# Two expert layers around an attention layer: four places for the first gathered rows, the last expert weights and the query weights loaded later, other orders of shared tiles and weighted sums

### What is the reference?

```python
def ffn(x):                                        # x: 1024 x 512
    scores = softmax(x @ router_w + router_b) + router_bias
    # 2 of 4 groups by their best score, then 2 of 16 experts within these
    gate = top2_of_kept_groups(scores)             # 1024 x 16, two entries a row
    for e in range(16):
        h = silu(x @ w1[e] + b1[e]) * (x @ w2[e] + b2[e])
        y += gate[:, e] * (h @ w3[e] + b3[e])
    z = (silu(x @ sw1 + sb1) * (x @ sw2 + sb2)) @ sw3 + sb3
    return y + z

x = x + 0.5 * ffn(layernorm(x))
x = x + attention(layernorm(x))                    # 4 x 256 tokens, 32 heads of 16, one key/value head, causal, ALiBi
x = x + 0.5 * ffn(layernorm(x))
```

### What was edited?

Jobs 2 and 3 get buffers of their own (the half of `turns2` that the expert layers leave unused), so the first four gathers need no wait. The last group of expert weights is issued only once these four gathers have landed. The query weights `wq` are issued behind the first four result tiles, no longer when the last job's `up` is done. Several shared steps and weighted sums change places: in the first layer `shared_down(4)` stands ahead of the jobs, in the second `shared_down(5)` behind them; `shared_down(7)` of the first layer stands behind the turns of the first attention tiles; in the second layer the second half of `shared_up(1)` and its activation stand behind the turns and copies of tiles 6 and 7.

```diff
+        xg_first = turns2[:, SHARED // P * DIM:].rearrange("p (c d) -> p c d", d=DIM)
...
-        def z_bank(f, t):
-            return PS_HT if (f, t) == (0, 4) else PS_Y + t % 2
+        def z_bank(t):
+            return PS_HT if t == 7 else PS_Y + t % 2
... (ffn_sp)
                 for e in range(0, E, EG):
+                    if e + EG == E:
+                        for j in range(4):
+                            nc.sync.wait_ge(sem(f"xg0_{j}"), 16)
...
-            if f == 0:
-                jobs = nc.sync.to_reg(2 * rest + 5)
-                nc.sync.wait_ge(sem("gu0"), jobs)
-                nc.sync.dma_start(wq, ...).then_inc(sem("wqkv_in"), 16)
...
             y_rows(range(4))
+            if f == 0:
+                nc.sync.dma_start(wq, ...).then_inc(sem("wqkv_in"), 16)
... (ffn_pool)
             def gather(j):
-                if j >= 2:
-                    pool.wait_ge(sem(f"xgt{f}"), j - 1)
-                pool.indirect_dma_start(xg[:, j % 2, :], ...).then_inc(sem(f"xg{f}_{j % 2}"), 16)
+                if j >= 4:
+                    pool.wait_ge(sem(f"xgt{f}"), j - 3 if j < 6 else j - 1)
+                place, n = (xg_first[:, j - 2, :], j) if j in (2, 3) else (xg[:, j % 2, :], j % 2)
+                pool.indirect_dma_start(place, ...).then_inc(sem(f"xg{f}_{n}"), 16)
... (ffn_act)
             if f == 1:
-                for t in range(EARLY):
-                    shared_silu(t)
+                shared_silu(0)
             for t in range(NT) if f == 0 else LN[1][-1]:
                 ...
+            if f == 1:
+                shared_silu(1)
... (ffn_dve)
                 ln_stats(1, BATCH - 1)
-                shared_h(0)
                 for t in LN[1][-1]:
                     ln_rows(1, t)
+                shared_h(0)
                 shared_h(1)
...
             biases_x(1)
-            if f == 1:
-                shared_x(4)
-                shared_x(5)
             biases_x(2)
+            shared_x(4)
... (behind the jobs)
-            if f == 0:
-                shared_x(4)
-                shared_x(5)
+            shared_x(5)
             shared_h(6)
             if f == 1:
-                shared_h(7)
                 for t in range(2):
                     pairs_x(t)
+                shared_h(7)
+                for t in range(2, 5):
+                    pairs_x(t)
                 shared_x(6)
-                for t in range(2, 6):
-                    pairs_x(t)
+                pairs_x(5)
                 shared_x(7)
... (att_dve)
             pairs_x(0)
-            shared_h(7)
             pairs_x(1)
             att_stats(0)
+            shared_h(7)
+            att_norm(0)
             shared_x(6)
+            pairs_x(2)
             shared_x(7)
-            att_norm(0)
-            pairs_x(2)
             pairs_x(3)
... (ffn_pe)
                 for t in LN[1][-1]:
                     xn_turn(f, t)
+                shared_up(1, 1, (1,))
...
             biases((0, 1))
-            if f == 1:
-                shared_down(4)
+            shared_down(4)
             ...
-            if f == 1:
-                shared_down(5)
             biases((2,))
             job_biases()
... (behind the jobs)
             pe.wait_ge(sem(f"h{f}"), 2 * rest + 5)
-            if f == 0:
-                shared_down(4)
-                pe.wait_ge(sem(f"y_sb{f}"), 2 * rest + 4)
-                shared_down(5)
+            pe.wait_ge(sem(f"y_sb{f}"), 2 * rest + 4)
+            shared_down(5)
             shared_up(f, 6)
             shared_up(f, 7)
             pe.wait_ge(sem(f"y_sb{f}"), 2 * rest + 5)
             shared_down(6)
-            shared_down(7)
+            return shared_down
... (att_pe)
-            pe.wait_ge(sem("s_x"), NT)
+            pe.wait_ge(sem("s_x"), NT - 2)
...
+                    if b == 0 and c == 2:
+                        pe.wait_ge(sem("s_x"), NT)
...
             for t in range(QT):
                 xa_turn(0, t)
+            shared_down(NT - 1)
             pe.wait_ge(sem("wqkv_in"), 32)
...
-            for t in range(EARLY):
-                shared_up(1, t)
+            shared_up(1, 0)
+            shared_up(1, 1, (0,))
```

More of the change, by code:

```diff
@@ L348, in ffn_sp @@
             outs = nc.sync.to_reg(16 * rest + 32)
-            if f == 0:
-                jobs = nc.sync.to_reg(2 * rest + 5)
-                nc.sync.wait_ge(sem("gu0"), jobs)
-                nc.sync.dma_start(wq, wqkv_in[:, 0:DIM].rearrange("(c p) n -> p c n", p=P)).then_inc(sem("wqkv_in"), 16)
             nc.sync.wait_ge(sem(f"y_out{f}_1"), outs)
@@ L360, in ffn_sp @@
             y_rows(range(4))
+            if f == 0:
+                nc.sync.dma_start(wq, wqkv_in[:, 0:DIM].rearrange("(c p) n -> p c n", p=P)).then_inc(sem("wqkv_in"), 16)
             nc.sync.wait_ge(sem("s_gu"), NT * f + NT)
@@ L515, in gather @@
             def gather(j):
-                if j >= 2:
-                    pool.wait_ge(sem(f"xgt{f}"), j - 1)
-                pool.indirect_dma_start(xg[:, j % 2, :], None, xn_dram,
-                                        bass.IndirectOffsetOnAxis(ap=listu[:, j:j + 1], axis=0)).then_inc(sem(f"xg{f}_{j % 2}"), 16)
+                if j >= 4:
+                    pool.wait_ge(sem(f"xgt{f}"), j - 3 if j < 6 else j - 1)
+                place, n = (xg_first[:, j - 2, :], j) if j in (2, 3) else (xg[:, j % 2, :], j % 2)
+                pool.indirect_dma_start(place, None, xn_dram,
+                                        bass.IndirectOffsetOnAxis(ap=listu[:, j:j + 1], axis=0)).then_inc(sem(f"xg{f}_{n}"), 16)
             def scatter(rows, buf, done):
@@ L1002, in shared_x @@
                 dve.wait_ge(sem("s_z"), NT * f + t + 1)
-                dve.scalar_tensor_tensor(out=x[:, t, :], in0=ps[:, z_bank(f, t), :], scalar=0.5, in1=x[:, t, :],
+                dve.scalar_tensor_tensor(out=x[:, t, :], in0=ps[:, z_bank(t), :], scalar=0.5, in1=x[:, t, :],
                                          op0=ALU.mult, op1=ALU.add).then_inc(sem("s_x"), 1)
@@ L1308, in xn_turn, with shared_up @@
             ins.then_inc(sem("xt"), 1)
-        def shared_up(f, t):
+        def shared_up(f, t, parts=(0, 1)):
             pe = nc.tensor
@@ L1314, in shared_up @@
                 pe.wait_ge(sem("s_h"), NT * f + t - 1)
-            for part in range(2):
+            for part in parts:
                 cols = slice(part * SHARED + half * P, part * SHARED + half * P + P)
@@ L1319, in shared_up @@
                     ins = pe.matmul(o, sw12[:, c, cols], xnT[:, 2 * pair:2 * pair + 2, c, :], start=(c == 0), stop=(c == KC - 1))
-            ins.then_inc(sem("s_gu"), 1)
+            if 1 in parts:
+                ins.then_inc(sem("s_gu"), 1)
         def ffn_pe(f):
@@ L1357, in shared_down @@
                 for c in range(SHARED // P):
-                    ins = pe.matmul(ps[:, z_bank(f, t), :], hidden[t // 2 % 2][:, c, t % 2 * P:(t % 2 + 1) * P], sw3s[:, c, :],
+                    ins = pe.matmul(ps[:, z_bank(t), :], hidden[t // 2 % 2][:, c, t % 2 * P:(t % 2 + 1) * P], sw3s[:, c, :],
                                     start=(c == 0), stop=(c == SHARED // P - 1 and not own))
@@ L1361, in shared_down @@
                     pe.wait_ge(sem("gateT"), 2 * f + 2)
-                    ins = pe.matmul(ps[:, z_bank(f, t), :], gateT[:, t, :], e3x[:], start=False, stop=True)
+                    ins = pe.matmul(ps[:, z_bank(t), :], gateT[:, t, :], e3x[:], start=False, stop=True)
                 ins.then_inc(sem("s_z"), 1)
@@ L1435, in turn @@
             def turn(j, par, n):
-                pe.wait_ge(sem(f"xg{f}_{par}"), n)
+                first = type(j) is int and j in (2, 3)
+                pe.wait_ge(sem(f"xg{f}_{j if first else par}"), n)
+                rows = xg_first if first else xg
                 for c in range(KC):
-                    ins = pe.transpose(ps[:, PS_XT + par, c * P:(c + 1) * P], xg[:, par, c * P:(c + 1) * P], ident)
+                    ins = pe.transpose(ps[:, PS_XT + par, c * P:(c + 1) * P], rows[:, par, c * P:(c + 1) * P], ident)
                 ins.then_inc(sem(f"xgt{f}"), 1)
@@ L1467, in ffn_pe @@
             up(0, 0)
-            turn(2, 0, 32)
+            turn(2, 0, 16)
             up(1, 1)
-            pe.wait_ge(sem("s_x"), NT * f + FIRST - 2 * (1 - f))
+            pe.wait_ge(sem("s_x"), NT * f + FIRST - 1)
             down(0, 0, expert(0))
-            turn(3, 1, 32)
+            turn(3, 1, 16)
             up(2, 0, 1)
             down(1, 1, expert(1))
-            turn(4, 0, 48)
+            turn(4, 0, 32)
             up(3, 1, 2)
@@ L1482, in ffn_pe @@
                 e3 = expert(2 * i + 3)
-                turn(2 * i + 5, 1, 16 * i + 48)
+                turn(2 * i + 5, 1, 16 * i + 32)
                 up(2 * i + 4, 0, 2 * i + 3)
@@ L1486, in ffn_pe @@
                 e4 = expert(2 * i + 4)
-                turn(2 * i + 6, 0, 16 * i + 64)
+                turn(2 * i + 6, 0, 16 * i + 48)
                 up(2 * i + 5, 1, 2 * i + 4)
@@ L1502, in ffn_pe, with att_pe @@
```

(11 more changed lines are left out.)

### What does the profiler show before the change?

The page is one execution under the profiler, slowest core; times in us unless marked ns, Lnnn a source line. Parts: engine busy times, 40 slices in busy tenths (PEclk is TensorE's granted clock), DMA queues, the critical chain, the costliest instruction groups (busy, mean ns, idle before and its releaser), DMA issues.

```text
span 462.5 us, 8464 instructions
## 1 busy us (share of the span) xinstructions
PE 405.2 (88%) x2848; PEld 286.2 (62%) x2849; DVE 261.4 (57%) x729; ACT 180.5 (39%) x300; POOL 163.1 (35%) x230
## 2 busy tenths in 40 slices
PE   1899779999988997879999899798989889999970
PEld 1686568888656766546665464344677558888740
DVE  5589402333359864888883983634239943333356
ACT  1321226655102222156662562573432316665300
POOL 2701226665303852343331341342001035666400
PEclk9999979999999999999999999899999999999996
DMA  7999964534577559202220200010120034544277
GB/s 221 310 373 314 324 216 143 177 114 144 197 260 234 169 141 212 61 24 78 72 78 3 72 4 5 3 71 24 46 92 1 1 92 130 168 130 153 95 296 277
DMA packets 48620, 63.88 MB, mean 138 GB/s; under 512 B 7750, under 2 KB 28070, under 8 KB 48548
## 3 DMA queue, kind: packets, MB, share of 16 engines
q1 hardware_dynamic: 40220, 41.51, 28.7%
q0 software_dynamic: 6368, 19.19, 13.1%
q10 hardware_dynamic: 2000, 2.76, 2.0%
HBM read 46.06 MB, written 19.79 MB: 142 GB/s over the span
## 4 chain that ended last, share of the span: by engine, by line
PE 64%; DVE 19%; DMA 9%; issue 4%; ACT 2%; SPq 1%; POOL 0%; DVEq 0%; POOLq 0%; ACTq 0%
PE ps L1454 14%; PE ps L1461 7%; PE ps L1608 6%; PE ps L1580 5%; PE ps L1523 5%; PE ps L1319 4%; DMA arena<-xn_dram,arena 4%; PE ps L1439 4%; PE ps L1552 3%; DVE arena L1161 2%; PE ps L1358 2%; PE ps L1566 2%; PE ps L1554 2%; PE ps L1590 2%; DMA q_dram<-arena 2%
## 5 line engine op out<-in xcount | busy, mean ns | idle before, releaser
L1454 PE MATMUL ps<-arena,wj 128*128 128x128 f32 x608 | 77.1, 281 | 0.0
L1161 DVE TENSOR_REDUCE arena<-ps 128x3 f32<-128x384 f32 x128 | 67.1, 550 | 14.7 <-PE ps L1554 13.7
L1454 PEld LDWEIGHTS ps<-arena,wj 128*128 128x128 f32 x608 | 73.7, 197 | 1.2 <-issue 1.1
L761 ACT ACTIVATE arena<-ps 128x768 f32<-128x768 f32 x64 | 51.7, 811 | 49.6 <-PE ps L1568 48.8
L592 POOL TENSOR_SCALAR_AFFINE_SELECT arena<-arena 128x512 f32<-128x512 f32 x64 | 41.1, 642 | 81.8 <-ACT arena L761 81.6
L1057 DVE SCALAR_TENSOR_TENSOR arena<-ps,arena 128x128 f32<-128x128 f32 x38 | 13.3, 351 | 87.4 <-ACT arena L677 87.4
L519 POOL DMA_INDIRECT arena<-xn_dram,arena x38 | 37.1, 976 | 68.8 <-PE ps L1439 42.3
L1319 PE MATMUL ps<-arena,turns 128*128 128x256 f32 x256 | 57.4, 380 | 0.0
L1319 PEld LDWEIGHTS ps<-arena,turns 128*128 128x128 f32 x256 | 48.2, 190 | 8.3 <-issue 2.2
L524 POOL DMA_INDIRECT y_dram<-arena x38 | 38.5, 1012 | 24.3 <-DVE arena L1064 15.2
L1552 PE MATMUL ps<-cb 128*128 128x256 bf16 x128 | 35.2, 275 | 5.7 <-DVE arena L1161 5.1
(11 more groups left out here) (187 smaller groups left out, 598.8 us busy)
## 6 DMA issues: line engine op xcount, KB each, us to landing
arena<-y_dram SPq DMA_DIRECT2D x16, 512.0 KB, 6.8
arena<-q_dram SPq DMA_DIRECT2D x36, 128.0 KB, 2.6
xn_dram<-arena SPq DMA_DIRECT2D x16, 256.0 KB, 5.9
w<-in_L_ffn_ew_dram SPq DMA_DIRECT2D x4, 1024.0 KB, 11.2
q_dram<-arena SPq DMA_DIRECT2D x16, 192.0 KB, 2.5
x<-_attn_hidden_states_dram SPq DMA_DIRECT2D x4, 512.0 KB, 5.9
out_dram<-x SPq DMA_DIRECT2D x8, 256.0 KB, 5.4
turns<-in_L_ffn_sw_dram ACTq DMA_DIRECT2D x3, 512.0 KB, 7.6
```

The costliest lines, as they stand in the source:

```text
L761: act.activation(pr[:, n % 2, pair, :], ps[:, bank:bank + 2, :].rearrange("p a b -> p (a b)")[:, 0:768], ACT.Exp).then_inc(sem("exp"), 1)
L1161: dve.tensor_reduce(m3[:, h:h + 1, :], ps[:, bank, 0:3 * P].rearrange("p (n k) -> p n k", n=3), AX_X, ALU.max).then_inc(sem("s_max"), 1)
L1454: ins = pe.matmul(o, wj[:, par, c, n * INTER:(n + 1) * INTER], xgT[:, par, c, :], start=(c == 0), stop=(c == KC - 1))
```

### How long did it take before?

| what | value |
|---|---|
| median of 3 runs | 466.49 us (464.44 to 469.51) |
| profiled execution, its own time | 464.24 us |
| profiled execution, its span | 462.5 us |
| TensorE (PE) busy | 405.2 us, 88% |
| VectorE (DVE) busy | 261.4 us, 57% |
| ScalarE (ACT) busy | 180.5 us, 39% |
| GpSimd (POOL) busy | 163.1 us, 35% |
| granted TensorE clock, mean | 0.98 |
| share of the chain that ended last: PE, DVE, DMA, issue | 64%, 19%, 9%, 4% |
| gathers from `xn_dram` on that chain | 4% |

### What was expected?

The prediction took the second gather round as bounding the job starts, in the first layer then the last weights near 68. Terms 1.6 + 2.2 + 0.9 + 0.4 - 0.7 = 4.4 us took 466.5 to about 462.3; 8 in 10 for 459.3 to 466.0.

### What happened to the run time?

The edit cost 1.2% of the run time.

| kernel | median us | lowest to highest, runs |
|---|---|---|
| before | 465.77 | 464.4 to 469.51, 10 |
| after | 471.99 | 470.59 to 473.19, 10 |

The ratio is 1.0118 with a 95% interval of 1.0084 to 1.0151. The forecast was 462.3 us.

The account below looks back on a forecast made before the run.

Parts of the forecast that it names:

- First layer, gain of 2.2 us: Start of first-layer jobs: second gather round leaves the chain, job 1's activation stays near 68, next two jobs' products already done; 2.2 us.
- First layer, the four places: First-layer job start: with four places all four gathers are issued at once, so the second round (6.53 us) leaves the chain.
- Start of attention, gain of 0.4 us: First attention norm: no wait for shared sums, plus an earlier statistic, 1.2 us; shared product behind turns takes back about 0.8.
- Second layer, gain of 1.6 us from the gathers: Second-layer job start: a 3.10 us gather leaves the chain; half taken as gain, as first gathers and up product still run.
- Front of the second layer, gain of 0.9 us: Second-layer front: copies at 342.05 (1.04 us) no longer stand behind both shared tiles; gain about 0.9 us.
- End, loss of 0.7 us: End of second layer: one more shared sum among the last weighted sums; cost 0.7 us.
- The way to a slower kernel: First layer into attention: queue dry in hold, last weights at 72 not 67, late query weights; about 469.5 us.
- late query weights: Start of attention, in the slower case: the late query weights hold up the first attention products by 3 us.

### Why the forecast of 462.3 us was wrong

**The main cause of the loss is the hold of the last expert weights.** ScalarE's loop over the jobs begins only when all expert weights have landed, and the queue that brings them was busy without a gap until then. The hold left it without work (113 and 199 GB/s in the two stretches from 50 to 60 us, 328 and 332 without the hold), the last weights landed 22.1 us behind the first gather's issue instead of 16.8, and TensorE stopped for 8.03 us instead of 2.71. With the hold alone taken out of the changed kernel it took 467.11 instead of 471.99 us, no longer apart from the kernel before (ratio 0.999, 0.9948 to 1.0032). With the four places and the hold alone put into the kernel before, that took 469.49 us (ratio 1.0083, 1.0044 to 1.0121), and the four places without the hold took 461.93 (four runs only; ratio 0.9899, 0.9818 to 0.9981). A second, smaller part is `shared_h(7)`, the shared layer's hidden tile 7, which moved behind the first statistics of attention: with it put back alone the changed kernel took 469.90 us, with both undone 465.82.

The points of the forecast, one by one (its terms add up to a gain of 4.4 us, which taken from 466.5 gives 462.1 and not 462.3; the slip changes nothing below):

- *First layer, gain of 2.2 us: wrong, and this is the step that failed.* The forecast said that the last weights "issued until about 58.0 before, are now issued when the gathers have landed, about 57, and need some 10 us", so that ScalarE's loop, which begins with the activation of job 1, stays near 68. The start was right: the new issue began 7.8 us behind the first gather's issue (about 8 forecast). The 10 us were too short. The last of the weights landed 14.3 us after the start of their issue (60.85 to 75.17), at 71.9 us and 14.6 us after it in the kernel with `shared_h(7)` put back, and at 71.22 and 13.9 us after it in the kernel before with the four places and the hold; the forecast had 67. The forecast set the end of the old issue against the start of the new one; the old issue had begun at 47.09, behind a full queue. The stretch from the first gather's issue to the activation went from 18.91 to 23.13 us: a loss of 4.2, not a gain. That the next two jobs' products were done ahead of the stop did not shorten what follows: from the activation to the end of the jobs 54.13 us, against 54.50 and 52.79 in two profiles of the kernel before.
- *First layer, the four places: the limit behind the gathers was not seen.* Without the hold, too, the activation of job 1 waits for the weights, which land 16.8 us behind the gather's issue (17.7 with four places alone in the kernel before). It comes at 17.8 to 18.7 us, against 18.91 and 17.82 in two profiles of the kernel before. In the first profile of the kernel before the weights had landed at 65.75 us. In the other kernels the activation follows 1.0 us behind the landing, which would be 66.75; it came at 67.92, held by the gather and its product. In the second profile the weights landed at 65.6, and the activation at 66.66 waited for them. So at most 1.2 us could be gained there, and with all four gathers issued at once the weights landed at 67.1, 1.4 us later than before.
- *Start of attention, gain of 0.4 us: wrong.* The forecast counted the earlier statistic as a gain and missed that `shared_down(6)` needs both hidden tiles of its pair, hence `shared_h(7)`, which moved behind it. TensorE waited 4.29 us and worked at half clock after it; the first query product came 20.67 us behind the jobs instead of 19.21. With `shared_h(7)` put back the time fell from 471.99 to 469.90 us, and without the hold from 467.11 to 465.82.
- *Second layer, gain of 1.6 us from the gathers: not there in the changed kernel.* Its job stretch took 65.34 us (64.99 and 65.23 before). In the timeline of the changed kernel TensorE now waits ahead of the first jobs, where `shared_down(5)` used to stand:

```profile
387.11 0.62 PE L1441 MATMUL ps<-cf,arena 128*128 128x128 f32 x4 [2.00 <-DMA arena<-xn_dram,arena]
...
388.55 1.12 PE L1441 MATMUL ps<-cf,arena 128*128 128x128 f32 x4 [0.81 <-DMA arena<-xn_dram,arena]
...
389.45 2.84 PE L1456 MATMUL ps<-arena,wj 128*128 128x128 f32 x16
```

  The second turn took 1.12 and the first product 2.84 us after the waits (0.62 and 1.95 elsewhere). The half clock goes with the missing gain. The three profiles in which the first product took 2.8 to 3.0 us had a stretch of 65.2 to 65.5 us; in three other variants it took 1.95 to 2.02 us, and the stretch 63.9 to 64.1, a gain of about 1 us. Two of these are the kernel before with the four places, with and without the hold, and keep the old order of `shared_down(5)`. The third, with the hold and `shared_h(7)` both undone, has the new order, but TensorE came late to the first turn and waited only 0.29 us. So about 1 us was gained where no half clock followed the wait. That the new order makes the wait is not shown, as no run changed that order alone.
- *Front of the second layer, gain of 0.9 us: right.* From the last output product of attention to the router product went from 11.94 us (331.20 to 343.14) to 11.22 (343.34 to 354.56), 0.7 us. Counted from the start of that product in the timelines, the four profiles with the old order show 12.10 or 12.11 us and the four with the new one 11.31 or 11.32, so this 0.8 us is not scatter.
- *End, loss of 0.7 us: not seen.* The last stretch was 24.29 us against 25.37 and 25.64, but a kernel with the old order had 23.58, so its scatter is larger than the term.
- *The way to a slower kernel was named and under-weighted.* That "the queue runs dry during the hold, the last weights land at 72 instead of 67" is what happened; they landed at 75.17, 4.0 us of it from a later start, and at 71.9 and 71.22 in the two other kernels with the hold. That way was put at about 469.5 us, which is 0.6% slower; slower by over 1%, as measured, had been given 0.06. The second half of that sentence, late query weights, was wrong: where `shared_h(7)` was early the query product followed on the product ahead of it within 0.1 us.

The half clock after a wait is a cost that no term of the forecast held. It is seen in rows at both levels: granted 0.50 at 75 to 80 us after the 8 us stop, with 2.07 us for the two job products that take 1.02 in the running loop of the same timeline; 3.75 against 1.88 us for four matmuls of the shared layer. The Trainium skill, TensorE: Matmul & The Clock Gate, Part 1: The HAM clock gate, says that an idle array falls to 1.2 GHz and that activity brings 2.4 GHz back. The trace agrees at both places: 0.50 behind each wait, and 1.00 from 85 us and from 149 us on.

### What carries over to other kernels?

- A bulk transfer that somebody waits for later is on the critical path already, if its queue has no gap until that wait. Before it is held back for the sake of a short one, take the end of the hold, add the time from the start of the issue until all has landed, and compare the sum with the landing without the hold. Here that was 57.3 + 14 = 71 against 67 us in two of the kernels; in the changed kernel the hold cost 4.9 us of the run, and the gathers that it sped up were not waited for.
- When two waits end close together (here the second gather with its product, and the last weights), removing one shows only the distance to the other. Read both ends before a term is put into the sum.
- When an operation is moved behind others on one engine, look up every wait of the other engines that counts it, also the ones that count in pairs.

### What did the runs show of the hardware?

- A gather of 128 rows of 512 elements took 7.42 and 6.53 us beside a full weight stream in the kernel before. In the changed kernel the four gathers issued during the hold took 3.5 to 3.7 us, and the two issued at 61.26 and 62.51, when the stream was back, 6.5 us. The Trainium skill, DMA: Bandwidth & Descriptors, Queues, rings and completion order, says that each DMA engine takes turns between the queues that have work, by packets; by that rule a gather shares its engines with the stream, and these durations agree with it.
- Two executions of one program differed by 1 to 2 us in single stretches of the profile, and the profiled execution of the changed kernel came 4.0 us later to the first gather than that of the kernel before, though their programs are the same up to there. With medians 6.2 us apart, the two profiles were 10.6 us apart; without the second profile of the unchanged kernel and the other variants, 2 us in attention would have been put down to the change.
